# Graph attention with a 30-step feed-forward loop: statistics taken one unit earlier in the loop, rstd one slot later, and the attention's tiny operations merged or given two tensors

**Profiler page.** How to read it: one execution, slowest core, us unless ns; L and a number is a source line. 1 busy time by engine, 2 the same in 40 slices (tenths; PEclk the granted TensorE clock), 3 DMA queues, 4 the chain that set the end, 5 groups by cost and what they waited for, 6 DMA issues and landing times.

```text
span 4579.8 us, 107029 instructions
## 1 busy us (share of the span) xinstructions
PE 4382.3 (96%) x36300; PEld 4268.9 (93%) x36300; DVE 4403.5 (96%) x9464; ACT 3625.5 (79%) x5378; POOL 3677.0 (80%) x2704
## 2 busy tenths in 40 slices
PE   7898897999999998999999989999999899999998
PEld 6777786999999998999999989999999899999998
DVE  7999998999999999999999999999999999999999
ACT  5777775788888876888888868888888688888886
POOL 4676665788888886888888868888888688888886
PEclk9999997999999999999999999999999899999999
DMA  1222223000000001000000020000000100000001
GB/s 57 70 69 69 72 69 112 9 0 0 0 0 0 0 9 64 0 0 0 0 0 0 0 73 0 0 0 0 0 0 0 37 0 0 0 0 0 0 0 37
DMA packets 87702, 85.51 MB, mean 19 GB/s; under 512 B 4720, under 2 KB 87536, under 8 KB 87664
## 3 DMA queue, kind: packets, MB, share of 16 engines
q1 hardware_dynamic: 87664, 85.08, 5.9%
HBM read 51.51 MB, written 33.55 MB: 19 GB/s over the span
## 4 chain that ended last, share of the span: by engine, by line
PE 81%; DVE 11%; issue 6%; POOL 1%; DVEq 1%; ACT 0%; DMA 0%; SPq 0%; POOLq 0%; ACTq 0%
PE ps L488 57%; PE ps L506 19%; PE ps L519 3%; DVE x_sb L678 3%; DVE nmx L703 1%; DVE x_st L739 1%; PE ps L435 1%; DVE g_st L748 1%; DVE hn L723 1%; DVE mxl L698 1%; DVE state L813 1%; DVE state L784 1%; DVE neg L731 0%; PE ps L470 0%; DVE st L803 0%
## 5 line engine op out<-in xcount | busy, mean ns | idle before, releaser
L379 POOL TENSOR_TENSOR state<-state,th 128x1024 f32<-128x1024 f32 x960 | 2313.3, 2410 | 499.7 <-ACT th L613 499.7
L488 PE MATMUL ps<-w_hi,g_hi 128*128 128x256 f32 x7680 | 2230.3, 290 | 2.8 <-DVE g_lo L793 2.8
L488 PE MATMUL ps<-w_lo,g_hi 128*128 128x256 f32 x7680 | 2144.8, 279 | 0.0
L488 PE MATMUL ps<-w_hi,g_lo 128*128 128x256 f32 x7680 | 2141.7, 279 | 0.0
L813 DVE SCALAR_TENSOR_TENSOR state<-ps,rstd,c_bc 128x256 f32<-128x256 f32 x3840 | 1585.8, 476 | 122.8 <-POOL rstd L372 112.1
L593 ACT ACTIVATE g_hi<-ps 128x1024 fp32r<-128x1024 f32 x960 | 988.7, 1030 | 699.2 <-PE ps L506 699.2
L488 PEld LDWEIGHTS ps<-w_hi,g_hi 128*128 128x128 f32 x7680 | 1455.7, 190 | 3.2 <-DVE g_lo L793 3.2
L488 PEld LDWEIGHTS ps<-w_lo,g_hi 128*128 128x128 f32 x7680 | 1458.1, 190 | 0.0
L488 PEld LDWEIGHTS ps<-w_hi,g_lo 128*128 128x128 f32 x7680 | 1453.6, 189 | 0.0
L803 DVE BATCH_NORM_STATS2 st<-state 128x6 f32<-128x512 f32 x1920 | 1256.5, 697 | 0.0
L506 PE MATMUL ps<-ident,state 128*128 128x128 f32 x7680 | 1017.8, 276 | 91.9 <-issue 56.0
(11 more groups left out here) (81 smaller groups left out, 2847.5 us busy)
## 6 DMA issues: line engine op xcount, KB each, us to landing
xin<-in_x SPq DMA_DIRECT2D x64, 256.0 KB, 2.7
xres<-in_x SPq DMA_DIRECT2D x64, 256.0 KB, 2.6
x_scratch<-xres SPq DMA_DIRECT2D x64, 256.0 KB, 2.2
x_sb<-x_scratch SPq DMA_DIRECT2D x32, 512.0 KB, 8.7
out<-x_sb SPq DMA_DIRECT2D x32, 512.0 KB, 2.9
gw<-in_L_gnn_W SPq DMA_DIRECT2D x1, 256.0 KB, 2.6
a_bc<-in_L_gnn_a SPq DMA_DIRECT2D x1, 256.0 KB, 4.0
adj_i<-in_adj SPq DMA_DIRECT2D x1, 256.0 KB, 4.3
```

The costliest lines, as they stand in the source:

```text
L379: nc.gpsimd.tensor_tensor(state[:, u], state[:, u], th[:, j % TR], ALU.add).then_inc(f_u, 1)
L488: last = nc.tensor.matmul(ps[:, q + t // 2, t % 2 * C:(t % 2 + 1) * C], g[:, r, t, c], w[:, c], start=(n == 0), stop=(n == len(parts) - 1))
```

**Timings so far.**

| what | value |
|---|---|
| PE, DVE, ACT, POOL busy, share of the span | 96%, 96%, 79%, 80% |
| 1000 to 1500 us (loop): PE, DVE, ACT, POOL busy, clock | 499.95, 483.07, 417.44, 431.46 us, 1.00 |
| 700 to 800 us (end of attention, start of loop): PE busy, clock | 67.97 us, 0.70 |
| ACT g_hi L593, silu L598, tanh L613, mean | 1030, 1049, 1060 ns |
| ACT g_lo L605, mean | 376 ns |
| POOL ve L368, mean (1000 to 1500 us) | 211 ns |
| POOL add L379: mean; idle before all 960 | 2410 ns; 499.7 us |
| DVE bn_aggr L763 and L773, mean (100 to 700 us) | 156, 156 ns |
| starts of two successive pairs of adds | 1198.30, 1205.88 us |

**Task.**

```python
def gnn(h, adj, W, a):                    # h: 64 graphs x 256 nodes x 256 features
    Wh = (h @ W).reshape(B, N, 4, 64)
    e = s_src[:, :, None, :] + s_dst[:, None, :, :]      # from Wh and a
    e = jnp.where(e > 0, e, 0.2 * e)
    e = jnp.where(mask, e, -jnp.inf)
    alpha = jnp.nan_to_num(softmax(e, axis=2))
    return elu(einsum('bijh,bjhd->bihd', alpha, Wh))

def step(h):                              # 30 times
    h = h + 0.01 * jnp.tanh(h)
    h = h * jax.nn.sigmoid(h)
    h = _layernorm(h, ln_w, ln_b)
    return jnp.einsum('bsc,dc->bsd', h, W) + b

x = x + gnn(_layernorm(x), adj, W, a)
x = x + ffn(_layernorm(x))                # ffn: the 30 steps
```

**Patch.** The attention: the row minimum of the negated masked scores is taken instead of the maximum, so the leaky relu of it is already the bias (one tiny operation instead of two) and the exponential has scale -1; bn_stats takes two blocks interleaved in one call and gives sums without bn_aggr (the factor ROOT goes into gain_t and gw); rnorm multiplies two tensors. The loop: DVE takes stats(u+4) where it took stats(u+3), and GpSimd computes the rstd of a pair in the slot with lag 5 instead of 4. The diff is cut to these.

```diff
-            nc.gpsimd.memset(gain_t[:], GAIN).then_inc(s_id, 1)
+            nc.gpsimd.memset(gain_t[:], GAIN * ROOT).then_inc(s_id, 1)
...
             def slot(k, j, live):
-                if live(4) and (j - 4) % 2 == 1:
-
-                    n, u = k * UNITS + j - 4, (j - 4) % UNITS
+                if live(5) and (j - 5) % 2 == 1:
+
+                    n, u = k * UNITS + j - 5, (j - 5) % UNITS
                     pair = slice(u - 1, u + 1)
                     pool.wait_ge(f_bn, n + 1)
...
-            scan_slots(pool, SLOTS, UNITS, (0, 4), slot)
+            scan_slots(pool, SLOTS, UNITS, (0, 5), slot)
...
-                        last = nc.scalar.activation(em[:, s % ER, h], em[:, s % ER, h], ACT.Exp,
+                        last = nc.scalar.activation(em[:, s % ER, h], em[:, s % ER, h], ACT.Exp, scale=-1.0,
...
+            n = step(V.tensor_scalar(gw[:, :, 0:C], gw[:, :, 0:C], ROOT, None, ALU.mult))
...
-                                                      in1=mask[:, s % NB], scale=1.0, scalar=-3e38,
-                                                      op0=ALU.add, op1=ALU.max, accum_out=mx[:, r, h:h + 1])
+                                                      in1=mask[:, s % NB], scale=-1.0, scalar=3e38,
+                                                      op0=ALU.add, op1=ALU.min, accum_out=neg_mx[:, r, h:h + 1])
...
-                    V.scalar_tensor_tensor(mxl[:, r], mx[:, r], SLOPE, mx[:, r], ALU.mult,
-                                           ALU.max).then_inc(s_mxl, 1)
-                    V.scalar_tensor_tensor(e_rows, e_rows, SLOPE, e_rows, ALU.mult, ALU.max).then_inc(s_l, 1)
-                    dve.wait_ge(s_mxl, h0 + s + 1)
                     freed(dve, s_exp, h0 + s - 1)
-                    V.tensor_scalar(nmx[:, r], mxl[:, r], -1.0, None, ALU.mult).then_inc(s_nmx, 1)
+                    V.scalar_tensor_tensor(nmx[:, r], neg_mx[:, r], SLOPE, neg_mx[:, r], ALU.mult,
+                                           ALU.min).then_inc(s_nmx, 1)
+                    V.scalar_tensor_tensor(e_rows, e_rows, SLOPE, e_rows, ALU.mult, ALU.min).then_inc(s_l, 1)
...
-                    for i in range(NB):
-                        last = V.bn_stats(x_st[:, r, i], xres[:, r, i])
-                    last.then_inc(s_xbn, 1)
+                    V.bn_stats(x_st[:, r].rearrange("p i s -> p (i s)"),
+                               xres[:, r].rearrange("p i c -> p c i")).then_inc(s_xbn, 1)
...
-                    V.tensor_scalar(rnorm[:, s % 4], rcp[:, s % 2], has_edge[:, s % NB:s % NB + 1], None,
+                    V.tensor_tensor(rnorm[:, s % 4], rcp[:, s % 2],
+                                    has_edge[:, s % NB:s % NB + 1].to_broadcast([P, HEADS]),
                                     ALU.mult).then_inc(s_rn, 1)
-                if live(-8) and j % 2 == 0:
-                    g = (j + 8) // 2
-                    r = g % 2
-                    dve.wait_ge(s_gbn, g0 + g + 1)
-                    dve.sem_inc(passed["dve"], 1)
-                    for i in range(NB):
-                        last = V.bn_aggr(g_mv[:, r, i], g_st[:, r, i])
-                    last.then_inc(s_gmv, 1)
...
-            for m in range(3):
+            for m in range(4):
                 stats(0, m)
...
-                        if not (isinstance(k, int) and k * UNITS + u + 3 >= SLOTS):
-                            stats(k * UNITS, u + 3)
+                        if not (isinstance(k, int) and k * UNITS + u + 4 >= SLOTS):
+                            stats(k * UNITS, u + 4)
```

More of the change, by code:

```diff
@@ L37 @@
 SLOTS = BATCHES * STEPS * UNITS
-SETUP_STEPS = 4 + 5 + 4 * CB + 4
+SETUP_STEPS = 4 + 5 + 1 + 4 * CB + 4
 DT = 3
@@ L82, in build @@
         exponent = sb("exponent", [P, 8])
-        eps_t = sb("eps_t", [P, 8])
         eps_sum = sb("eps_sum", [P, 8])
@@ L108, in build @@
         xres = sb("xres", [P, 2, NB, C])
-        g_st = sb("g_st", [P, 2, NB, 6])
-        g_mv = sb("g_mv", [P, 2, NB, 2])
+        g_st = sb("g_st", [P, 2, NB, 3])
         g_ve = sb("g_ve", [P, 2, NB])
@@ L117, in build @@
         rh = sb("rh", [16, 2, HEADS, N], F32R)
-        mx = sb("mx", [P, 2, HEADS])
-        mxl = sb("mxl", [P, 2, HEADS])
+        neg_mx = sb("neg_mx", [P, 2, HEADS])
         nmx = sb("nmx", [P, 2, HEADS])
@@ L124, in build @@
         neg = sb("neg", [P, 2, NB, C])
-        x_st = sb("x_st", [P, 2, NB, 6])
-        x_mv2 = sb("x_mv2", [P, 2, NB, 2])
+        x_st = sb("x_st", [P, 2, NB, 3])
         x_ve = sb("x_ve", [P, 2, NB])
         x_rs = sb("x_rs", [P, 2, NB])
-        x_mv = sb("x_mv", [P, HALVES, 2])
+        x_mean = sb("x_mean", [P, HALVES])
         x_rstd = sb("x_rstd", [P, HALVES])
@@ L173, in build @@
         s_gbn = sem("g_bn")
-        s_gmv = sem("g_meanvar")
         s_gve = sem("g_ve")
@@ L187, in build @@
         s_ttr = sem("scores_masked")
-        s_mxl = sem("max_lrelu")
         s_nmx = sem("neg_max")
@@ L202, in build @@
         s_xbn = sem("x1_bn")
-        s_xmv = sem("x1_meanvar")
         s_xve = sem("x1_ve")
@@ L263, in slot @@
                     g, r = j, j % 2
-                    freed(sp, s_xmv, k * GBODY + g - 1)
+                    freed(sp, s_xbn, k * GBODY + g - 1)
                     sp.sem_inc(passed["sp"], 1)
@@ L304, in _ @@
             nc.gpsimd.memset(exponent[:], -0.5).then_inc(s_id, 1)
-            nc.gpsimd.memset(eps_t[:], EPS).then_inc(s_id, 1)
-            nc.gpsimd.memset(gain_t[:], GAIN).then_inc(s_id, 1)
+            nc.gpsimd.memset(gain_t[:], GAIN * ROOT).then_inc(s_id, 1)
             nc.gpsimd.memset(avg[:], 1.0 / C).then_inc(s_id, 1)
             nc.gpsimd.memset(eps_sum[:], EPS * C).then_inc(s_id, 1)
-            pool.wait_ge(s_id, 12)
+            pool.wait_ge(s_id, 11)
             def slot(k, j, live):
@@ L331, in slot @@
                     r = g % 2
-                    pool.wait_ge(s_gmv, k * GBODY + g + 1)
-                    nc.gpsimd.tensor_tensor(g_ve[:, r], g_mv[:, r, :, 1], eps_t[:, 0:NB],
+                    pool.wait_ge(s_gbn, k * GBODY + g + 1)
+                    nc.gpsimd.tensor_tensor(g_ve[:, r], g_st[:, r, :, 2], eps_sum[:, 0:NB],
                                             ALU.add).then_inc(s_gve, 1)
@@ L348, in slot @@
                     r = g % 2
-                    pool.wait_ge(s_xmv, k * GBODY + g + 1)
-                    nc.gpsimd.tensor_copy(x_mv[:, bass.ds(k * HBODY + 2 * g, NB)], x_mv2[:, r]).then_inc(s_xmc, 1)
-                    nc.gpsimd.tensor_tensor(x_ve[:, r], x_mv2[:, r, :, 1], eps_t[:, 0:NB],
+                    pool.wait_ge(s_xbn, k * GBODY + g + 1)
+                    nc.gpsimd.tensor_copy(x_mean[:, bass.ds(k * HBODY + 2 * g, NB)], x_st[:, r, :, 1]).then_inc(s_xmc, 1)
+                    nc.gpsimd.tensor_tensor(x_ve[:, r], x_st[:, r, :, 2], eps_sum[:, 0:NB],
                                             ALU.add).then_inc(s_xve, 1)
@@ L379, in slot @@
                     nc.gpsimd.tensor_tensor(state[:, u], state[:, u], th[:, j % TR], ALU.add).then_inc(f_u, 1)
-            scan_slots(pool, SLOTS, UNITS, (0, 4), slot)
+            scan_slots(pool, SLOTS, UNITS, (0, 5), slot)
         @block.tensor
         def _(pe):
-            pe.wait_ge(s_id, 12)
+            pe.wait_ge(s_id, 11)
             pe.wait_ge(s_in, 7 * 16)
@@ L635, in _ @@
             step(last)
-            dve.wait_ge(s_id, 12)
+            dve.wait_ge(s_id, 11)
             step(V.tensor_scalar(neg_ident[:], ident[:], -1.0, None, ALU.mult))
@@ L652, in _ @@
             step(V.tensor_scalar(c_bc[:], c_sum[:], GAIN, None, ALU.mult))
+            n = step(V.tensor_scalar(gw[:, :, 0:C], gw[:, :, 0:C], ROOT, None, ALU.mult))
+            dve.wait_ge(s_set, n)
             for k in range(CB):
@@ L674, in slot @@
                     freed(dve, s_te, h0 + s - ER + 1)
-                    freed(dve, s_mxl, h0 + s - 1)
+                    freed(dve, s_nmx, h0 + s - 1)
                     dve.sem_inc(passed["dve"], 1)
@@ L722, in slot @@
                     for i in range(NB):
-                        last = V.tensor_scalar(hn[:, r, i], xin[:, r, i], g_mv[:, r, i, 0:1],
+                        last = V.tensor_scalar(hn[:, r, i], xin[:, r, i], g_st[:, r, i, 1:2],
                                                g_rstd[:, r, i:i + 1], ALU.subtract, ALU.mult)
@@ L736, in slot @@
                     dve.wait_ge(s_x1, g0 + g + 1)
-                    freed(dve, s_xmv, g0 + g - 1)
-                    for i in range(NB):
-                        last = V.bn_stats(x_st[:, r, i], xres[:, r, i])
-                    last.then_inc(s_xbn, 1)
+                    freed(dve, s_xve, g0 + g - 1)
+                    freed(dve, s_xmc, g0 + g - 1)
+                    dve.sem_inc(passed["dve"], 1)
+                    V.bn_stats(x_st[:, r].rearrange("p i s -> p (i s)"),
+                               xres[:, r].rearrange("p i c -> p c i")).then_inc(s_xbn, 1)
                 if live(-8) and j % 2 == 0:
@@ L746, in slot @@
                     freed(dve, s_hn, g0 + g - 1)
```

(7 more changed lines are left out.)

**After the run.** Slower: a run takes 46.6% more time than it did.

The changed kernel takes 6720.89 us in the median (6720.07 to 6722.33) against 4585.49 us, a ratio of 1.466 (95% interval 1.464 to 1.469). Lines have moved: L813 is L788 after, L793 is L768, L506 is L498, L379 is L371, L372 is L364, L368 is L360, L755 is L747, g_lo's L605 is L597 (L605 after is the tanh, L613 before), and L693 takes the place of L698 and L703.

The account below looks back on a forecast made before the run. The prediction took PE to bound the loop before and a chain spanning two units to bound it after: 4585 - 80 (attention) + 1848 (loop) + 50 (clock), about 6400 us, range 6200 to 6800.

Parts of the forecast that it names:

- the rival named in the forecast: Loop: next_state's rstd is bound by the statistics, earlier statistics hide 0.36 us, attention's gain stands, 4490 us; faster given 0.08.
- The ring spans two units instead of three: Loop: the closed chain through next_state, transposes, tanh, add and rstd spans two units, 5.75 us each instead of 3.83.
- The count of three units before: Loop before the change: about 11.5 us of chain over three units is 3.83 us each, what the loop takes today.
- its 7.65: Loop before: two units take 7.65 us, from add starts at 1198.30 and 1205.88 and the table's busy PE.
- The length of the ring: Loop: starts and durations of the chain's steps add up to about 11.5 us with the hops.
- The cost of the clock: Loop: PE idle a third of the time lowers the clock and lengthens the transposes, some 50 to 100 us more.
- 80 us gained in the attention: Attention: some 1.4 of 5.7 us per half goes, but PE's work leaves only about 10%, so 80 us, not 180.
- TensorE without a gap before: Loop before the change: PE has no gap, two units taking 7.65 us.
- 1848 + 50: Loop: 480 pairs times 3.85 us lost to the shorter span is +1848 us, plus 50 us for the lower clock.

**Why the prediction was right, and where its steps missed.**

The main cause is the place of the rstd in GpSimd's list. GpSimd, ScalarE and VectorE take up their work in the order of their lists. With the new lag the rstd of units (u, u+1) stands behind the addition for u+5 instead of the one for u+4, and next_state(u) needs it. This alone, put into the kernel before, gives 6727.9 us (1.466 times), the whole of the change's 6720.9 us; the earlier statistics alone give 4587.2 us (0.9998 times), and the attention's part alone 4620.6 us. So the rival named in the forecast, an rstd bound by its statistics, is out.

- **The ring spans two units instead of three: right.** The forecast was a dependence that closes on itself: next_state, rest, transposes, g_hi, silu, g_lo, tanh, addition, rstd, next_state, some 11.5 us long, spanning three units before and two now. In the trace of the changed kernel each of these steps starts about as the one before ends, and VectorE's idle time in front of next_state grew from 122.8 to 2222.0 us, 2127.3 of them for the rstd. With the addition done on half of its columns, 1.09 us shorter, the changed kernel took 830 us less (one execution, 5891.3 us), though GpSimd had been idle for 2718 us in front of its additions. The Trainium skill says in "Perfetto Trace Analysis", section "Tensor Engine Instruction (MATMUL, LD_WEIGHTS)", that ScalarE, VectorE and GpSimd are strictly first in, first out; the trace agrees: in the changed kernel GpSimd was idle from 2209.75 to 2215.07 us with the statistics ready since 2202.39, and still its ve started only at 2217.43, as the addition ahead of it in the list ended (2215.07 + 2.39), and the rstd 0.34 us after ve's start.
- **The count of three units before: right in its outcome, loose in its reason.** The rstd is computed for pairs. So in the kernel before the path of 11.5 us leads from the second unit of a pair three units on, to the first unit of a later pair, and back to a second unit it takes one more unit of the engines' work, such as the 3.78 us of TensorE between the transposes at 1205.39 and at 1209.17. That makes (11.45 + 3.78) / 2 = 7.62 us a pair, where 131 additions in the 500 us from 1000 to 1500 us give 7.63. (The two starts that the forecast names for its 7.65 are only 7.58 us apart.) In the changed kernel the path closes after two units, on the first unit of the next pair, with nothing added. This is read from the lists and the timeline; no run separates it.
- **The length of the ring: right.** It was put at 11.5 us at full clock. The turns of the changed kernel in which the clock was at its full level take 11.45 us. Two of them, and the turn from 2207.00, in windows from one next_state to the next (the clock is the third number from the end):

```profile
2024.16:2035.61 11.45, 7.91 (x66) 7.73 (x66) 7.39 (x15) 6.38 (x8) 6.52 (x5) 1.00 0.00 0
2085.43:2096.88 11.45, 7.93 (x66) 7.75 (x66) 7.39 (x15) 6.38 (x8) 6.53 (x5) 1.00 0.00 0
2207.00:2219.52 12.52, 9.32 (x67) 9.10 (x66) 7.50 (x14) 6.81 (x9) 6.65 (x5) 0.86 0.00 0
```

- **The cost of the clock: mis-sized.** 50 to 100 us were allowed for it, of which the sum took 50, and it is some 320 us. Turns at full clock would have cost the loop 480 x (11.45 - 7.65) = 1824 us; it lost (6720.5 - 783.8) - (4579.8 - 783.1) = 2140 us. TensorE idles before the transposes of each turn (2.60 us in the one from 2207.00; it is some 73% busy), and the mean granted clock is 0.89 over the run where it was 0.977. From 1000 to 1500 us only 10 of the 40 turns take less than 11.5 us, the mean is 12.19. Of these 0.74 us the time from the transposes to g_hi has 0.31 and the time from silu to g_lo, which waits for a small product of TensorE, 0.44. The forecast had named the transposes alone.
- **80 us gained in the attention: wrong.** The failed step is that nmx's 602 ns and rnorm's 667 ns were taken as a cost of those operations, to go when they are merged or have two tensors. They are waits for GpSimd. In the kernel before nmx took 0.16 us at 299.75 and 1.23 us at 305.64, where GpSimd was at work from 304.73 to 307.92, and rnorm ended at 302.48 us as GpSimd's operation did at 302.46:

```profile
301.19 1.27 POOL L344 TENSOR_TENSOR xres<-xres,neg 128x512 f32<-128x512 f32 x1 [3.20 <-DVE neg L731]
...
301.60 0.88 DVE L755 TENSOR_SCALAR rnorm<-rcp,has_edge 128x4 f32<-128x4 f32 x1
```

  And the waits stayed: mxl, nmx and rnorm took 1447 ns a half, the two that are left take 1571. The same is in the trace of the changed kernel. Its timelines of VectorE and of GpSimd:

```profile
302.97 0.93 DVE L747 TENSOR_TENSOR rnorm<-rcp,has_edge 128x4 f32<-128x4 f32 x1
...
309.60 0.68 DVE L693 SCALAR_TENSOR_TENSOR nmx<-neg_mx 128x4 f32<-128x4 f32 x1
...
319.73 1.11 DVE L747 TENSOR_TENSOR rnorm<-rcp,has_edge 128x4 f32<-128x4 f32 x1
```

```profile
302.61 1.27 POOL L336 TENSOR_TENSOR xres<-xres,neg 128x512 f32<-128x512 f32 x1 [3.30 <-DVE neg L723]
...
308.99 1.28 POOL L319 TENSOR_TENSOR xres<-xres,state 128x512 f32<-128x512 f32 x1
...
319.56 1.26 POOL L319 TENSOR_TENSOR xres<-xres,state 128x512 f32<-128x512 f32 x1
```

  The tiny operation ends when GpSimd's does: 303.90 and 303.88, 310.28 and 310.27, 320.84 and 320.82. Where nmx starts while GpSimd is idle it takes 0.14 us (at 305.54; GpSimd's operations end at 305.32 and start again at 305.64). The Trainium skill states in "SBUF — State Buffer", section "SBUF: two separate sides", that VectorE operations with two SBUF inputs share a port pair with GpSimd operations that read SBUF, one holding it for its whole duration; the trace agrees, and by that rule the new form was no way out. What did fall, bn_aggr (2 x 156 ns a half) and the leaky relu of the scores (1394 to 1212 ns), went for the most part into gaps of VectorE (192.38 us busy of 200 where it was 199.03): the loop began at 783.8 us where it was 783.1, or, over four profiles with each attention, at 780.4 us in the mean where it was 786.7. Which wait took up the rest was not isolated.
- **TensorE without a gap before: wrong by 0.8%.** The ring was taken as just fitting behind TensorE's work. It was in fact slightly longer: with the rstd moved one place forward and the statistics a unit earlier, the kernel takes 4543.9 us (0.992 times, 0.9901 to 0.9934).

The miss in the attention (80 us) and that of the loop (2140 us where 1848 + 50 were forecast, nearly all of it the clock's share) push the same way and make up the 321 us between the 6400 us forecast and the 6720.9 measured.

**What to carry to other kernels.**

An item's place in an engine's list is a dependence like any other. Ahead of moving one, write down the ring that closes through it, add up its durations and divide by the number of units it spans: this kernel had 11.5 us over three units beside TensorE's 3.8 us a unit, so it had no unit to give away, and a lag of one more cost 46%, while one less gained 0.8%. Where an item serves a pair of units, count the span from pair to pair. The idle time of an engine does not show that its work is off the path, and a tiny operation that took 600 ns in the mean and 150 at best was a wait here: look at what ends with it on the other engines before changing its form.

**What was not expected of the hardware.**

- nmx and rnorm, VectorE's operations on 128 x 4 elements, took from 0.15 us up to 1.24 us with a scalar operand (602 and 667 ns in the mean) and from 0.15 up to 1.58 us with two tensors (639 and 932 ns); the long ones whose times are given above ended with an operation of GpSimd's.
- With a pause of TensorE in each turn of 12.4 us (2.60 us in the one from 2207.00), the mean granted clock was 0.89; with half of the addition left out and a turn of 10.65 us it was 0.97 from 2000 to 4000 us. The shorter addition thus paid back more than its own length, 1.72 us a pair for 1.09.
- With the attention changed and the loop as before the kernel took 0.6 to 0.7% longer, and it lost the time in its unchanged loop (3838 us, and 3826 with all tiles at their old addresses, against 3797). Why stays open.
